# Key norms by two-pass Gram blocks in the first layer, denominators by all-ones matmuls in the second

**Profiler page.** The page is one execution under the profiler, slowest core; times in us unless marked ns, Lnnn a source line. Parts: engine busy times, 40 slices in busy tenths (PEclk is TensorE's granted clock), DMA queues, the critical chain, the costliest instruction groups (busy, mean ns, idle before and its releaser), DMA issues. The chain is left out here.

```text
span 2375.1 us, 27437 instructions
## 1 busy us (share of the span) xinstructions
PE 2218.0 (93%) x9314; PEld 1610.4 (68%) x9314; DVE 1570.5 (66%) x2570; ACT 827.6 (35%) x1751; POOL 1405.8 (59%) x1145
## 2 busy tenths in 40 slices
PE   8899999999999999999997598799999999976998
PEld 5477777777777777777774343477777777744887
DVE  2588888888888888888871689444444444404666
ACT  2233333333333333333331144334434344311332
POOL 0288887888777888877880000577777777602221
PEclk9799999999999999999998899899999999997999
DMA  2100000000000000000003000111011111010111
GB/s 86 52 21 20 27 27 14 26 13 27 27 27 14 27 14 27 27 27 14 1 1 150 0 0 0 66 52 53 27 52 46 33 52 33 7 69 14 40 46 36
DMA packets 14706, 76.79 MB, mean 32 GB/s; under 512 B 1698, under 2 KB 2178, under 8 KB 13218
## 3 DMA queue, kind: packets, MB, share of 16 engines
q1 hardware_dynamic: 14578, 75.18, 9.4%
HBM read 74.26 MB, written 0.92 MB: 32 GB/s over the span
## 5 line engine op out<-in xcount | busy, mean ns | idle before, releaser
L469 POOL TENSOR_TENSOR l_prod<-l_prod 125x256 f32<-125x256 f32 x672 | 483.9, 739 | 227.9 <-DVE l_prod L531 225.3
L531 DVE TENSOR_TENSOR l_prod<-l_side,l_xq 125x512 f32<-125x512 f32 x672 | 460.5, 685 | 92.7 <-PE l_side L661 87.0
L412 ACT ACTIVATE l_probs<-l_slots,mask_bias 125x448 f32<-125x448 f32 x384 | 240.8, 635 | 567.9 <-PE l_slots L603 567.7
L815 DVE TENSOR_TENSOR l_scaled<-l_slots,rk 125x896 f32<-125x896 f32 x192 | 209.6, 1091 | 308.8 <-PE l_slots L868 306.6
L795 POOL TENSOR_TENSOR l_acc<-l_acc,l_probs 125x896 f32<-125x896 f32 x160 | 337.5, 2109 | 116.6 <-ACT l_probs L757 114.1
L660 PE MATMUL l_side<-norm_lo,l_chi 128*125 128x512 f32 x768 | 379.5, 494 | 5.4 <-DVE l_prod L531 5.3
L612 PE MATMUL l_psO<-l_probs,l_nat 125*128 125x448 f32 x768 | 349.0, 538 | 0.0
L463 POOL TENSOR_TENSOR l_acc<-l_acc,l_probs 125x896 f32<-125x896 f32 x160 | 338.1, 2113 | 0.0
L879 PE MATMUL l_psO<-l_probs,l_nat 125*128 125x448 f32 x768 | 320.1, 539 | 2.1 <-ACT l_probs L757 2.1
L757 ACT ACTIVATE l_probs<-l_scaled 125x896 f32<-125x896 f32 x192 | 182.7, 952 | 348.5 <-DVE l_scaled L815 336.7
L661 PE MATMUL l_side<-norm_hi,l_chi 128*125 128x512 f32 x768 | 302.5, 394 | 0.0
(11 more groups left out here) (181 smaller groups left out, 3725.8 us busy)
## 6 DMA issues: line engine op xcount, KB each, us to landing
l_land<-in_ctxT SPq DMA_DIRECT2D x32, 750.0 KB, 4.3
l_nat<-in_ctxN SPq DMA_DIRECT2D x32, 750.0 KB
post_we<-in_experts SPq DMA_DIRECT2D x20, 384.0 KB, 3.1
pre_wqT<-in_wqT SPq DMA_DIRECT2D x1, 2048.0 KB, 7.3
mid_wo<-in_wo SPq DMA_DIRECT2D x1, 2048.0 KB, 10.7
mid_fac<-in_factors SPq DMA_DIRECT2D x1, 2048.0 KB, 15.3
mid_wq<-in_wq SPq DMA_DIRECT2D x1, 2048.0 KB, 20.2
post_wo<-in_wo SPq DMA_DIRECT2D x1, 2048.0 KB, 9.5
```

The lines of the kernel that those rows point to most:

```text
L412: act.activation(P[t % NP][:, HALF * i:HALF * i + HALF], bank_of("S", t, i)[0:KT, 0:HALF], ACT.Exp, bias=m.mask_bias[:, b, t:t + 1]).then_ ...
L469: pool.tensor_tensor(buf[:, :, 0:C // 2], buf[:, :, 0:C // 2], buf[:, :, C // 2:C], ALU.add).then_inc(s.half_sum, 1)
L531: dve.tensor_tensor(prod[g % NPROD][:, :, :], bank, xt.unsqueeze(1).to_broadcast([KT, 4, C]), ALU.mult).then_inc(s.side_dve, 1)
L815: dve.tensor_tensor(scaled[t % 2][:, :].rearrange("p (a h q) -> p a h q", a=2, q=QS), src, rk.to_broadcast([KT, 2, H // 2, QS]), ALU.mult) ...
```

**Timings so far.**

| what | value |
|---|---|
| median of 3 runs | 2378.61 us |
| profiled execution | 2376.87 us |
| its span | 2375.1 us |
| PE busy in the span | 2218.0 us (93%) |
| DVE busy | 1570.5 us (66%) |
| ACT busy | 827.6 us (35%) |
| POOL busy | 1405.8 us (59%) |
| window 100 to 700 us (first layer): PE, DVE, ACT, POOL busy | 595.69, 507.08, 223.33, 479.89 us |
| window 1700 to 2070 us (second layer): PE, DVE, ACT, POOL busy | 370.00, 167.10, 143.06, 267.65 us |
| granted TensorE clock in these two windows | 0.99, 1.00 |

**Task.**

```python
def rmsnorm(x, g, eps=1e-5):
    var = jnp.mean(jnp.square(x), axis=-1, keepdims=True)
    return x * jax.lax.rsqrt(var + eps) * g
...
k = (encoder_hidden_states @ Wk).reshape(B, Skv, H, D)
...
k = rmsnorm(k, gk)
scores = jnp.einsum('bqhd,bkhd->bhqk', q, k) * scale
attn = jax.nn.softmax(scores, axis=-1)
out = jnp.einsum('bhqk,bkhd->bqhd', attn, v)
```

**Patch.** First layer: all 48 norm blocks of a batch now use the Gram matrices in two passes, with the product on VectorE. 36 go on as N blocks did; the 12 A blocks, one in each key tile, get their product in a buffer of their own, and ScalarE sums it. The buffers for N products are five instead of four, their sums come three blocks later instead of two, and STEPS is rewritten. The weights' copy for A blocks is no longer loaded or split. Second layer: the denominators are summed by two matmuls with an all-ones matrix, which leaves them on all 128 partitions, and the reciprocals are taken there.

```diff
-NPROD, LAG_N, NLOW = 4, 2, 4
-BLOCKS = [(t, g) for t in range(NT) for g in range(DVE_G + t % 2)]
-SQUARED = [t for t in range(NT) if t % 2 == 0]
-NBLK, NSQ = len(BLOCKS), len(SQUARED)
+NPROD, NPROD_ACT, LAG_N, NLOW = 5, 2, 3, 4
+NBLK = NT * DVE_G
...
-STEPS = ["MNMANM", "MNMNNM"] + ["NMNAMNM", "NMNNMNM"] * 2 + ["NNMANMN", "NNMNNMN", "NNMANMN", "NTNNTNN", "NANNNN", ""]
+STEPS = ["MNMNM", "MNAMNMN", "NMNAMNNM", "NMANMNM", "NMNAMNNM", "NMNAMNM", "ANMNNMN", "NNMANMN", "NAMNNMA", "NTANTNN", "ANNA", ""]
...
-            sp.dma_start(wk1[:, :], a.wk1).then_inc(s.ld_w1, 16)
...
-            def norms(n):
-
-                b, t = JOBS[n].b, SQUARED[JOBS[n].i]
-                act.wait_ge(s.side_pe, n + 1)
+            def add_up(n):
+
+                b, t, at = JOBS[n].b, JOBS[n].i, number(n, "A") - 1
+                act.wait_ge(s.side_dve, number(n, "MTNA"))
                 if t == 0:
                     need(act, s.rk_pre, b)
-                bank = side[n % 3]
                 for c in range(4):
-                    sq = bank[0:KT, 128 * c:128 * c + 128]
-                    last = act.activation(sq, sq, ACT.Square, accum_out=msq[:, t, 12 + c:13 + c])
-                last.then_inc(s.side_act, 1)
+                    whole = prod_act[at % NPROD_ACT][:, c, :]
+                    last = act.activation(whole, whole, ACT.Copy, accum_out=msq[:, t, 12 + c:13 + c])
+                last.then_inc(s.sum_act, 1)
...
             def multiply(n):
...
+                if kind == "N":
+                    need(dve, s.sum_dve, at + 1 - NPROD)
+                    to, t = prod[at % NPROD], i // DVE_G
+                else:
+                    need(dve, s.sum_act, at + 1 - NPROD_ACT)
+                    to, t = prod_act[at % NPROD_ACT], i
...
-                    if kind == "A":
-                        pe.matmul(bank[0:KT, :], clo[b % 2][:, keys], m.norm_hi[:, cols], start=True, stop=False)
-                    pe.matmul(bank[0:KT, :], chi[b % 2][:, keys], m.norm_lo[:, cols], start=kind == "N", stop=False)
+                    pe.matmul(bank[0:KT, :], chi[b % 2][:, keys], m.norm_lo[:, cols], start=True, stop=False)
                     last = pe.matmul(bank[0:KT, :], chi[b % 2][:, keys], m.norm_hi[:, cols], start=False, stop=True)
```

And in the second layer:

```diff
             def invert(b):
 
                 dve.wait_ge(s.den, b + 1)
-                dve.reciprocal(m.inv[0:QBLK, :], norm_banks[0:QBLK, 0, 0:TT]).then_inc(s.inv, 1)
+                need(dve, s.o_done, 2 * b)
+                for half in range(2):
+                    dve.reciprocal(inv[:, half, :], norm_banks[:, half, 0:HALF]).then_inc(s.inv, 1)
...
-                dve.wait_ge(s.spread, 2 * b + 2)
-                dve.tensor_tensor(o, norm_banks[:, :, 0:HALF], o, ALU.mult).then_inc(s.o_done, 1)
+                for half in range(2):
+                    dve.wait_ge(s.inv, 2 * b + half + 1)
+                    dve.tensor_tensor(o[:, half, :], inv[:, half, :], o[:, half, :], ALU.mult).then_inc(s.o_done, 1)
...
-                need(pe, s.o_done, b)
-                for j in range(QBLK):
-                    last = pe.matmul(norm_banks[:, 0, 0:TT], m.row_of[0:KT, 127 - j:255 - j], acc[:, TT * j:TT * j + TT],
-                                     start=j == 0, stop=j == QBLK - 1)
+                need(pe, s.inv, 2 * b)
+                for half in range(2):
+                    last = pe.matmul(norm_banks[:, half, 0:HALF], m.ones[0:KT, :], acc[:, HALF * half:HALF * half + HALF],
+                                     start=True, stop=True)
                 last.then_inc(s.den, 1)
-
-            def spread(b):
-
-                pe.wait_ge(s.inv, b + 1)
-                for half in range(2):
-                    for j in range(4):
-                        last = pe.matmul(norm_banks[:, half, TT * j:TT * j + TT], m.ident[:, 4 * half + j:4 * half + j + 1].to_broadcast([128, 128]), m.inv[:, :],
-                                         start=True, stop=True)
-                    last.then_inc(s.spread, 1)
```

More of the change, by code:

```diff
@@ L59, in plan @@
             STEP_JOBS[b, t] = [add(kind, b + 1 if kind in "MT" else b) for kind in STEPS[t] if kind in "NA" or b + 1 < B]
-    assert all(made[kind, b] == n for b in range(B) for kind, n in zip("MTNA", (2 * NT, 2, NBLK, NSQ)))
+    assert all(made[kind, b] == n for b in range(B) for kind, n in zip("MTNA", (2 * NT, 2, NBLK, NT)))
 plan()
-COUNTS = {kinds: list(itertools.accumulate(job.kind in kinds for job in JOBS)) for kinds in ("A", "N", "MTN")}
+COUNTS = {kinds: list(itertools.accumulate(job.kind in kinds for job in JOBS)) for kinds in ("N", "A", "MTNA")}
 def number(n, kinds):
@@ L74, in job_at, with first_of @@
     return JOBS.index(Job(kind, b, i))
+def first_of(b, kind):
+    return job_at(kind, b, 0)
 def last_of(b, kinds):
@@ L145, in before_attention @@
     s = semaphores(sem, tag, LN_SEMAPHORES + ["ld_x", "ld_mask", "ld_const", "ld_w0", "ld_w1", "const", "ready", "on_act", "on_dve", "xnT",
-                 "fold", "w_hi", "g_hi", "mcount"])
+                 "fold", "g_hi", "mcount"])
     jobs = [("act", "fold", i) for i in range(8)]
@@ L159, in before_attention @@
         wkT1 = sb("wkT1", [HD, H, C], F32)
-        wk1 = sb("wk1", [C, 512], F32)
         fold = sb("fold", [128, H, KC, C], F32)
@@ L180, in _ @@
             layer_norm_scalar(act, m, s)
-            act.wait_ge(s.ld_w1, 32)
-            act.activation(m.norm_hi[:, NG * 512:], wk1[:, :], ACT.Copy).then_inc(s.w_hi, 1)
             for n, (who, kind, i) in enumerate(jobs):
@@ L214, in _ @@
             dve.tensor_reduce(msum[:, :], maskf[:, :, :], AX.X, ALU.add).then_inc(s.mcount, 1)
-            dve.wait_ge(s.w_hi, 1)
-            dve.tensor_tensor(m.norm_lo[:, NG * 512:], wk1[:, :], m.norm_hi[:, NG * 512:].bitcast(F32),
-                              ALU.subtract).then_inc(s.const, 1)
             for n, (who, kind, i) in enumerate(jobs):
@@ L248, in _ @@
                     if i == 0:
-                        pe.wait_ge(s.ld_w1, 32)
+                        pe.wait_ge(s.ld_w1, 16)
                     for c in range(4):
@@ L293, in first_attention @@
         "scores", "probs", "pv", "acc", "den", "inv", "spread", "o_raw", "o_done",
-        "side_pe", "side_dve", "side_act", "half_sum", "ksum", "rk_pre"])
+        "side_pe", "side_dve", "half_sum", "sum_dve", "sum_act", "rk_pre"])
     NP = 3
@@ L311, in first_attention @@
         prod = [sb(f"prod{i}", [KT, 4, C], F32) for i in range(NPROD)]
+        prod_act = [sb(f"prod_act{i}", [KT, 4, C], F32) for i in range(NPROD_ACT)]
         msq = sb("msq", [KT, NT, H], F32)
@@ L339, in side_done @@
         def side_done(eng, n):
[L341 to L344, removed]
+            eng.wait_ge(s.side_dve, number(n, "MTNA"))
         @block.sync
@@ L381, in nat_high @@
                 if b > 0:
-                    act.wait_ge(s.side_dve, number(last_of(b - 1, "N"), "MTN"))
+                    act.wait_ge(s.side_dve, number(last_of(b - 1, "NA"), "MTNA"))
                 act.activation(xq[:, :, :], nat[b % 2][:, :, :], ACT.Copy).then_inc(s.nat_hi, 1)
-            def norms(n):
-                b, t = JOBS[n].b, SQUARED[JOBS[n].i]
-                act.wait_ge(s.side_pe, n + 1)
+            def add_up(n):
+                b, t, at = JOBS[n].b, JOBS[n].i, number(n, "A") - 1
+                act.wait_ge(s.side_dve, number(n, "MTNA"))
                 if t == 0:
                     need(act, s.rk_pre, b)
-                bank = side[n % 3]
                 for c in range(4):
-                    sq = bank[0:KT, 128 * c:128 * c + 128]
-                    last = act.activation(sq, sq, ACT.Square, accum_out=msq[:, t, 12 + c:13 + c])
-                last.then_inc(s.side_act, 1)
+                    whole = prod_act[at % NPROD_ACT][:, c, :]
+                    last = act.activation(whole, whole, ACT.Copy, accum_out=msq[:, t, 12 + c:13 + c])
+                last.then_inc(s.sum_act, 1)
             def norms_out(b):
-                act.wait_ge(s.ksum, NBLK * (b + 1))
-                act.wait_ge(s.side_act, NSQ * (b + 1))
+                act.wait_ge(s.sum_dve, NBLK * (b + 1))
+                act.wait_ge(s.sum_act, NT * (b + 1))
                 act.activation(m.rk[:, b, :, :], msq[:, :, :], ACT.Copy, bias=RMS_EPS, scale=1.0 / HD).then_inc(s.rk_pre, 1)
@@ L432, in _ @@
                         if JOBS[n].kind == "A":
-                            norms(n)
+                            add_up(n)
                 values_out(b)
@@ L467, in halve @@
                 buf = prod[(number(n, "N") - 1) % NPROD]
-                pool.wait_ge(s.side_dve, number(n, "MTN"))
+                pool.wait_ge(s.side_dve, number(n, "MTNA"))
                 pool.tensor_tensor(buf[:, :, 0:C // 2], buf[:, :, 0:C // 2], buf[:, :, C // 2:C], ALU.add).then_inc(s.half_sum, 1)
@@ L498, in keep_max @@
                 else:
-                    dve.wait_ge(s.side_dve, number(job_at("M", b, JOBS[n].i - 2), "MTN"))
```

(38 more changed lines are left out.)

**After the run.** Change in run time: -1.7%.

The kernel after takes 2336.74 us (median of 6 runs, 2336.32 to 2339.42), the kernel before 2378.9 us on the same chip (6 runs, 2377.42 to 2379.71). The ratio is 0.9826, with a 95% interval from 0.9813 to 0.9839: 42 us less.

What follows compares the result with a forecast made beforehand. The prediction took TensorE to bound both attention layers. Gains of 12 us (first layer), 1 us (prologue) and 18 us (second layer) sum to 31 us, giving 2347 us, between 2328 and 2364 us.

Steps and rivals of the forecast that it cites:

- the price of the exchange: Second layer: replacing the denominators' sums and spread, 3.6 us a batch, by two matmuls of 1.5 us saves 33 us over 16 batches.
- TensorE's wait for the reciprocals: Second layer: two reciprocals of about 3.2 us each on VectorE make TensorE wait about 0.7 us a batch, 12 us in all.
- the end of the second layer: Second layer's last batch: its chain becomes 2.5 us longer.
- the first layer: First layer: 96 dropped passes save 23 us, TensorE's waits for side banks give back about 11; net gain about 12 us.
- the shorter prologue: Prologue of the first layer: being shorter, it gains under 1 us.
- The rival that didn't come: VectorE bounds the first layer and reciprocals stall TensorE some 3 us a batch: near 2395 us; chance of slower 0.04.

**Why the prediction was right, and where it was not.**

**The main cause.** The kernel became 42 us faster because it takes work from TensorE, which bounds both layers, and most of it in the second. There each batch had two groups of sixteen small fp32 records, for the sums and the spread of the denominators, that held TensorE for 3.6 us (1.77 and 1.80); two all-ones matmuls of 448 columns hold it for 1.51 us. With the second layer's part alone the kernel took 2354.1 us instead of 2380.4, 26 of the 42 us; with these two matmuls issued twice it took 2361.5 us, 22 to 25 us more than the changed kernel. With the first layer's part alone it took 2362.6 us, 18 us less.

**Right: the price of the exchange.** The forecast said 2.1 us less of TensorE in each of 16 batches. The distances give 3.6 - 1.51 = 2.1 us, and a batch became 1.95 us shorter (36.06 to 34.11 us). But only 15 of the 16 exchanges lie between batches, and the last one had been counted in the end's chain too: 2 us too much in the sum.

**Mis-sized: TensorE's wait for the reciprocals.** The forecast took two reciprocals of 3.2 us, and from them a wait of 0.7 us a batch, 12 us in all (16 times 0.7 is 11). They took 2.9 us each, 5.77 us together. The distance between two tiles' value matmuls grew once a batch, from 2.74 to 2.82 us. With the reciprocals cut to 112 columns each, a batch became 0.11 us shorter, 1.6 us in all, so this term was 10 us too large. The mechanism was right, and the size of the reciprocals was not. In one batch the scaling that had to follow them ended at 1574.38 us, 6.72 us behind the first reciprocal's start, and the wait had moved TensorE's starts by 0.09 us. Reciprocals longer by 0.6 us, as forecast, would have moved them by about 0.7 us; this is worked out from these rows, and no run made them longer.

**Right: the end of the second layer.** The last batch's chain was forecast 2.5 us longer and is 2.6 us longer (7.4 against 4.8 us): there nothing hides the reciprocals.

**Mis-sized: the first layer.** The forecast was 23 us for 96 passes, less 11 us of waiting, so 12 us. Measured were 16.8 us between the traces and 18 us with this part alone. In the 15 batches between the first and the last shift the passes should give 21 us, and 12.4 were kept. The 9 us given back there are near the 10 that the forecast had for as many batches, but that is luck, since they are a difference of three things of which it named one, VectorE. By the distances between starts, in us a batch: the wait for VectorE's product grew by 0.13. ScalarE, which the forecast didn't look at, costs 0.97: its new sums end so late in a batch that it makes the next queries' high part late, and TensorE waits for that. With the last summed block moved two jobs forward and nothing else, the kernel took 2325.2 us, and 13.8 us came out of those 15 batches. Against that the change gained 0.6 which the forecast didn't see either: in the kernel before TensorE waited at four places of a batch for ScalarE to square a block in a bank that it needed, and that is gone. 1.41 + 0.6 - 0.97 - 0.13 gives 0.9 us, and 0.83 were measured. The last batch then gave 4.4 us. 1.4 of it are its six passes; the rest the forecast did not see, and 1.7 us of that is a shorter wait for GpSimd's running sum.

**Wrong: the shorter prologue.** It was to bring under 1 us and brought nothing that shows: the first shift came 1.0 us later. The first layer norm's input landed later, and its first statistics started at 13.5 us instead of 12.8; but with the second layer's part alone, and so with the old prologue, they started at 14.1 us. The first shift stood at 100.0 to 101.0 us in the three traces with the old prologue and at 100.2 to 101.0 in the five with the new one.

**How the sum came out.** Between the traces the first layer gave 16.8 us where the forecast had 12, the prologue -1.0 where it had 1, the second layer 26.7 where it had 18; the stretch between the layers and the end, which it had at nothing, took 3.7 and 1.2 us. That is 37.6 us for 31, and the medians lie 42 us apart. So the 10 us between the predicted 2347 us and the measured 2336.7 are the size of the mis-sized wait only by chance: the other errors cancel.

**The rival that didn't come.** VectorE as the bound of the first layer, with reciprocals that stall TensorE for 3 us a batch, would have ended near 2395 us. It was busy for 521.03 of 600 us, 87%, against 85% before and about 88% forecast, and the stall was 0.1 us a batch.

**What to carry to other kernels.**

Price a matmul by the distance between two starts, and a small one of a fp32 group too: sixteen records of 112 columns cost TensorE 1.8 us, four of 448 columns 1.5 us, and the second kind also left the result on all partitions, so that the other sixteen fell away. Before charging a long operation of another engine to the bound one, count how much queued work that doesn't need it stands ahead; here 5.8 us of reciprocals cost 0.1 us within a batch and 4.2 us more than short ones at the end of the layer. When a change moves work to an idle engine, look at what that engine has to deliver next at the turn of a loop: ScalarE was busy for 48% of the window from 100 to 700 us and still cost TensorE 1 us a batch. Look too at how long each reader holds a bank that TensorE needs: four squares there cost TensorE 0.15 us at each of four places in a batch, and show as idle time of its weight load, not of its matmuls.

**What the hardware showed that I had not expected.**

A wait of TensorE costs more than its idle time in the profile. At the turn of a batch the profile shows 0.50 us idle, and the starts are 0.97 us later than without the wait, because the records' own durations, 0.37 us for 448 columns that add 0.20 us to a stream, cover 0.17 us, and the two records behind the wait start 0.42 and 0.31 us before their successors instead of 0.21. The Trainium skill, "TensorE: Matmul & The Clock Gate", section "Step-by-step: what each phase is for", says that a stream hides each matmul's drain under the next one's fill, while an isolated matmul pays for it. This agrees: records 0.37 us long start 0.20 us apart in a stream, and the one behind the wait took 0.42 us to its successor.

The reciprocal costs by the element. 448 columns took 2926 ns and 112 columns 827 ns, so 6.2 ns for each further one ((2926 - 827) / 336), where the product of 512 elements took 684 ns, 1.3 ns each. The Trainium skill, "VectorE: DVE Perf Modes", section "First, the fixed hardware budget", states that the reciprocal is an iterative divide with a repeat count of 8. That fits the higher price, though the ratio here is nearer to 5 than to 8; part of the product's 1.3 ns is a fixed cost, and no run here separates it.

The same stretch of the program can run at another granted clock, and so take longer, where its work is the same. At the end of the first layer TensorE waits 2.80 us for GpSimd in the kernel before, and its spread of sixteen records took 2.04 us, at a granted clock of 1.00 from 1248 to 1254 us, the stretch of the sums and the spread. With the third pass left out it waited 2.81 us at the same place, and the same spread took 3.76 us, at a mean granted clock of 0.57 from 1233 to 1241 us, near the lower of the two levels (1.2 of 2.4 GHz). With ScalarE's last block moved forward the wait was shorter, 2.18 us, and the spread still took 3.64 us. What decides it these runs don't show.
